# Spectral layers: the feed-forward part one step further back, its activation in the middle of ScalarE's step

### What is the reference?

```python
def _attention(x, aw, ab, pw, pb):
    qkv = (x @ aw + ab).reshape(B, S, H, 3 * HD)
    q, k, v = jnp.split(qkv, 3, axis=-1)
    qk = _hamilton(_to_quaternion(q), _to_quaternion(k))   # x, differences, roll, cos(x)
    qkv_p = _hamilton(qk, _to_quaternion(v))
    f = jnp.fft.fftn(qkv_p.astype(jnp.complex64), axes=(-3, -2))
    out = jnp.fft.ifftn(f * _spectral_filter(S), axes=(-3, -2)).real
    a = out[..., 0] * (1.0 + 0.1 * _modulation(S))
    return a.reshape(B, S, E) @ pw + pb

def _layer(x, p):
    ln1w, ln1b, aw, ab, pw, pb, ln2w, ln2b, fw, fb, mw, mb = p
    x = x + _attention(_layernorm(x, ln1w, ln1b), aw, ab, pw, pb)
    h = _layernorm(x, ln2w, ln2b)
    h = jax.nn.gelu(h @ fw + fb, approximate=False) @ mw + mb
    return x + h
```

### Which lines change?

The feed-forward part of a step works on the sequence three steps back instead of two. On TensorE its hidden layer (`hidden`) moves from between the two products of differences to right behind `turn`, ahead of the frequency product and the projection; the output layer (`out`) moves ahead of the second product of differences. On ScalarE the activation (`gelu`) moves from behind the second differences to right behind `turned`, ahead of `evict`, and the first differences are evicted ahead of `normal_c`. VectorE keeps its order and adds the output of the sequence three steps back. Eight steps of a layer instead of ten are in the hardware loop, and one more step follows the last layer.

```diff
--- before.py
+++ after.py
@@ -2216,14 +2216,14 @@
     for g in range(-3, 0):
         at(g)
     for layer in range(H1.LAYERS):
-        for c in range(2):
+        for c in range(4):
             at(layer * SEQS + c)
-        with eng.Fori(1, SEQS // 2 - 2) as j:
+        with eng.Fori(2, SEQS // 2 - 2) as j:
             for u in range(2):
                 body(Place(layer, j * 2 + u, u))
         for c in range(SEQS - 4, SEQS):
             at(layer * SEQS + c)
-    for g in range(2):
+    for g in range(3):
         at(H1.STEPS + g)
 
 
@@ -2492,7 +2492,7 @@
 
             def back(p):
                 pe.wait_ge(y_add.sem, y_add.at(p.g - 1, 1))
-                pe.wait_ge(m_add.sem, m_add.at(p.g - 2, 1))
+                pe.wait_ge(m_add.sem, m_add.at(max(p.g - 3, -2) if isinstance(p.g, int) else p.g - 3, 1))
                 bias(proj_b, p)
                 pe.wait_ge(filtered.sem, filtered.at(p.g, 1))
                 for t in range(ST):
@@ -2511,7 +2511,7 @@
                     end.then_inc(h_mm.sem, 1)
 
             def out(p):
-                pe.wait_ge(y_add.sem, y_add.at(min(p.g + 1, H1.STEPS - 1) if isinstance(p.g, int) else p.g + 1, 1))
+                pe.wait_ge(y_add.sem, y_add.at(min(p.g + 2, H1.STEPS - 1) if isinstance(p.g, int) else p.g + 2, 1))
                 pe.wait_ge(m_add.sem, m_add.at(p.g - 1, 1))
                 bias(mp_b, p)
                 for b in range(HB):
@@ -2535,28 +2535,27 @@
                           stop=True).then_inc(d_mm.sem, 1)
 
             def body(p):
-                here, ahead, behind = p.real(), p.on(2).real(), p.on(-2).real()
+                here, ahead, behind = p.real(), p.on(2).real(), p.on(-3).real()
                 if p.on(-1).real():
                     back(p.on(-1))
                 if ahead:
                     turn_normal_a(p.on(2))
                 if here:
                     turn(p)
+                if behind:
+                    hidden(p.on(-3))
+                if here:
+                    to_frequencies(p)
                 if ahead:
                     project(p.on(2), 0)
                     project(p.on(2), 1)
-                if here:
-                    to_frequencies(p)
+                    project_differences(p.on(2), 0)
+                if p.on(-2).real():
+                    turn_normal_c(p.on(-2))
                 if behind:
-                    turn_normal_c(p.on(-2))
-                if ahead:
-                    project_differences(p.on(2), 0)
-                if behind:
-                    hidden(p.on(-2))
+                    out(p.on(-3))
                 if ahead:
                     project_differences(p.on(2), 1)
-                if behind:
-                    out(p.on(-2))
 
             steps_of_all_layers(pe, body)
 
@@ -2629,17 +2628,16 @@
                     normal_a(p.on(2))
                 if here:
                     turned(p)
+                if p.on(-3).real():
+                    gelu(p.on(-3))
                 if ahead:
                     evict(p.on(2))
+                    differences(p.on(2), 0)
                 if behind:
                     normal_c(p.on(-2))
                 if ahead:
-                    differences(p.on(2), 0)
                     turns_of(p.on(2))
                     differences(p.on(2), 1)
-                if behind:
-                    gelu(p.on(-2))
-                if ahead:
                     cosines(p.on(2))
 
             steps_of_all_layers(act, body)
@@ -2763,8 +2761,8 @@
                     part_turns(p.on(2))
                 if next_one:
                     components(p.on(1))
-                if p.on(-2).real():
-                    add_gelu(p.on(-2))
+                if p.on(-3).real():
+                    add_gelu(p.on(-3))
                 if next_one:
                     multiply_last(p.on(1))
 
```

### What did one profiled run look like?

The page is one execution under the profiler, slowest core; times in us unless marked ns, Lnnn a source line. Parts: engine busy times, 40 slices in busy tenths (PEclk is TensorE's granted clock), DMA queues, the critical chain, the costliest instruction groups (busy, mean ns, idle before and its releaser), DMA issues. The chain is left out here.

```text
span 3740.9 us, 67125 instructions
## 1 busy us (share of the span) xinstructions
PE 2732.8 (73%) x15772; PEld 2046.5 (55%) x15773; DVE 2262.5 (60%) x7419; ACT 1739.0 (46%) x4688; POOL 1384.7 (37%) x1758
## 2 busy tenths in 40 slices
PE   4777777760688454099688888879688888888878
PEld 2555555550687343088555555555366666666655
DVE  4676677763343455144455555546678888888864
ACT  3555555540233111033255555542477767667642
POOL 2222222225100442600066776751345445454421
PEclk7777777775899675599788898888689989889889
DMA  5000000000111111111100000010000000000000
GB/s 163 1 1 1 1 1 1 1 1 34 38 39 40 27 24 6 45 40 40 44 7 6 7 9 6 7 40 0 1 0 1 1 0 1 0 1 1 0 1 23
DMA packets 74229, 61.55 MB, mean 16 GB/s; under 512 B 11620, under 2 KB 66628, under 8 KB 73511
## 3 DMA queue, kind: packets, MB, share of 16 engines
q1 hardware_dynamic: 65448, 42.00, 3.8%
q0 software_dynamic: 8576, 17.58, 1.9%
HBM read 34.70 MB, written 24.84 MB: 16 GB/s over the span
## 5 line engine op out<-in xcount | busy, mean ns | idle before, releaser
L1896 POOL TENSOR_SCALAR grp_e<-grp_e,grp_inverse 128x256 f32<-128x256 f32 (+1 forms) x512 | 381.9, 764 | 153.6 <-DVE grp_inverse L2114 153.1
L2015 ACT ACTIVATE grp_e<-grp_s_all,grp_low 128x256 f32<-128x256 f32 (+1 forms) x512 | 229.3, 449 | 248.9 <-DVE grp_low L2094 245.8
L2094 DVE CUSTOM_DVE_ANT_0 grp_s_all<-grp_ps_s,grp_table 128x256 f32<-128x256 f32 (+1 forms) x512 | 172.8, 355 | 98.8 <-PE grp_ps_s L1947 75.4
L2520 PE MATMUL spec_ps_y<-spec_mp_w,spec_hT 128*128 128x128 f32 x1024 | 145.3, 300 | 114.1 <-ACT spec_hT L2620 114.1
L682 PE MATMUL moe_ps_n<-ident,moe_row 128*128 128x128 f32 x148 | 45.0, 304 | 250.0 <-DMA moe_row<-slots_in 249.6
L749 DVE TENSOR_TENSOR moe_hiddenT<-moe_silu,moe_ps_b 128x512 f32<-128x512 f32 x146 | 100.3, 687 | 203.8 <-PE moe_ps_b L690 195.3
L2430 POOL TENSOR_TENSOR spec_dT<-spec_xT_a 128x255 f32<-128x255 f32 x64 | 55.1, 860 | 426.4 <-ACT spec_xT_a L2584 426.4
L2520 PEld LDWEIGHTS spec_ps_y<-spec_mp_w,spec_hT 128*128 128x128 f32 x1024 | 130.6, 206 | 139.6 <-ACT spec_hT L2620 138.6
L1109 PE MATMUL mix_ps_t<-ident,mix_p_all 128*128 128x128 f32 x384 | 113.9, 356 | 110.7 <-DVE mix_p_all L1377 110.4
L1947 PE MATMUL grp_ps_s<-grp_xT,grp_qT 64*128 64x256 f32 (+1 forms) x1024 | 172.4, 419 | 30.4 <-DVE grp_low L2094 29.6
L1087 PE MATMUL mix_ps_s<-mix_kx,mix_qT 128*128 128x144 f32 (+1 forms) x532 | 184.4, 440 | 9.4 <-ACT mix_qT L1196 8.6
(11 more groups left out here) (368 smaller groups left out, 8216.0 us busy)
## 6 DMA issues: line engine op xcount, KB each, us to landing
moe_row<-slots_in SPq DMA_DIRECT2D x150, 64.0 KB, 1.8
slots_out<-moe_out SPq DMA_DIRECT2D x144, 64.0 KB, 1.6
slots_in<-zeros SPq DMA_DIRECT2D x1, 4800.0 KB, 18.5
moe_w<-in_moe_w SPq DMA_DIRECT2D x2, 2048.0 KB, 10.2
slots_in<-moe_rows_in,moe_slot_now POOLq DMA_INDIRECT x128, 2.2
out<-x SPq DMA_DIRECT2D x1, 2048.0 KB, 8.7
one_found<-slots_out,one_slot_now POOLq DMA_INDIRECT x76
grp_found<-slots_out,grp_slot_now POOLq DMA_INDIRECT x64
```

The costliest lines, as they stand in the source:

```text
L1896: pool.tensor_scalar(e[:, t, h, 0:keys(t)], e[:, t, h, 0:keys(t)], inverse[:, t, h:h + 1], None, ALU.mult).then_inc(shared.sem, 1)
L2015: act.activation(e[:, t, h, 0:keys(t)], s_all[:, h % 4, 0:keys(t)], ACT.Exp, bias=low[:, t, h:h + 1], scale=-1.0, accum_out=total[:, t, h: ...
L2094: dve.tensor_tensor_reduce(s_all[:, h % 4, 0:keys(t)], ps_s[score_bank(t, h // 2, fronted)][h % 2][:, 0:keys(t)], table[:, h, P * t:P * t ...
L2520: end = pe.matmul(attn_y[:, t, :], hT[:, b, t * P:(t + 1) * P], mp_w[:, p.layer, b, :], start=False, stop=(t == ST - 1 and b == HB - 1), s ...
```

### What were the times without the change?

| | |
|---|---|
| median of three runs | 3730.17 us (3725.27 to 3736.18) |
| profiled execution | 3742.66 us, span 3740.9 us |
| granted TensorE clock, whole span | 0.818 |
| PE busy | 2732.8 us (73%) |
| DVE busy | 2262.5 us (60%) |
| ACT busy | 1739.0 us (46%) |
| POOL busy | 1384.7 us (37%) |

### Did it help?

The kernel now needs 1.4% less time.

The changed kernel took 3677.0 us (median of four runs, 3669.8 to 3687.4) against 3730.1 us before: 53.1 us less, a ratio of 0.9857 with a 95% interval of 0.983 to 0.9885. The prediction had said 3708 us. The profiled execution has a span of 3669.2 us.

A forecast was written before the change was run, and what follows sets the result against it. It took a loop through all engines to bound the 64 spectral steps, VectorE being fullest. From 3730 us, minus 24 for the shorter path, plus 5 for the extra step, with a little for looped steps: 3708 us, range 3655 to 3775.

The forecast's parts named there:

- The full-clock step: ScalarE's path in each spectral step: 2.36 us leave, 1.99 us of hidden layer come ahead; 0.37 us less, 24 over 64 steps.
- VectorE's wait for the output layer: VectorE in the spectral steps: its 144.5 us wait for the output layer's matmuls goes, one for the rounded turns replaces it.
- The clock: Looped spectral steps: eight fewer at 1.55 us more each are worth 12 us, of which none to two thirds was counted.
- The strongest way to the slower side: TensorE's idle time gathers ahead of the attention's output; 20 more clock falls at about 3 us add 60, ending at 3770.
- One more step behind the last layer: After the last layer: one more step, its few matmuls and one activation, costs about 5 us by estimate.

### Why was the prediction right in direction and too small by more than half?

**The outcome and its cause.** The kernel went from 3730.1 to 3677.0 us, where 3708 had been predicted. The change acts in 64 steps, in which TensorE's granted clock falls to its lower level now and then; such a stretch is called a fall here, and a step without one a full-clock step. The main cause of the gain is that the falls cost about half of what they did. In the profiled pair the 63 steps from the first to the last became 62 us shorter: about 24 us because a full-clock step takes 13.40 us instead of 13.78, and the larger part, some 39 us, because less time is lost to falls. Over the 58 steps from the sixth on, the time above full-clock steps was 77.7 us before and 39.0 us after. What falls cost is shown by two runs with three otherwise idle matmuls added to each step: the kernel before took 3679.2 us with them against 3739.0 without, its order untouched, and the changed kernel 3633.5 us, with all steps from the sixth on at the full-clock time. Their 63 steps were 64 us shorter than without the matmuls in the one, which still kept some 13 us of falls, and 41 us shorter in the other.

**The full-clock step: the size came out by luck.** The prediction took 2.36 us (activation and table load) off ScalarE's tail, put 1.99 us (hidden layer) ahead of the projection, and arrived at 0.37 us a step; measured were 0.38. It had set the frequency product against ScalarE's wait for the second differences, as if that wait went. It grew, from 0.51 us in a full-clock step to 0.85, since the output layer's 2.05 us of matmuls now stand ahead of them; the prediction gave that move no cost. With the output layer put back behind the second differences, and all else as changed, that wait vanished, a full-clock step took about 12.75 us and the kernel 3600.5 us, 0.9635 of before where the change has 0.9857. VectorE was then busy 97% of the time: its work is the next limit. With the lag of three steps alone and the old orders, a full-clock step took 13.53 us. So the 0.38 us are 0.25 won by the lag, 0.78 won by the early hidden layer and activation (with what moved beside them), and 0.65 lost to the early output layer. The prediction's 0.37 priced the middle part alone, at half of what it gave; the other two, which it left out, took about 0.40 away.

**VectorE's wait for the output layer: right.** It was to go and a wait for the rounded turns to come in its place: 144.5 us became 9.6, and the wait for the turns rose from 6.6 to 51.1 us.

**The clock: the step that failed.** The prediction tied the long steps to the hardware loop: eight fewer looped steps at 1.55 us each, 12 us at most, of which its sum counted about 3. That price was right for the kernel before: with eight looped steps instead of ten and nothing else it took 3727.9 us against 3739.0, 11 us less. But the changed kernel has undisturbed steps inside the loop too (13.40 us at a granted clock of 1.00), so all 64 steps were at stake. The term came to some 39 us in the profiled pair, three times the most that was allowed for it.

**The strongest way to the slower side did not come.** It was that TensorE's idle time gathers ahead of the attention's output, so that the clock falls in most steps, at about 3 us a fall. The idle time did gather there: the wait for VectorE's add rose from 39.3 to 108.5 us. But in those 58 steps the clock fell 27 times, where it had fallen 25 times before, and a fall cost 1.4 us on average (39.0 / 27), where it had cost 3.1 (77.7 / 25). After the change 31 of the 58 steps had no fall, 13 of the others lost about 0.95 us (13.40 to 14.35), and 8 lost 1.5 us or more.

**Why a fall is cheaper.** The falls were shorter: 116 us in all at the lower level against 164. And each of these us cost less, 0.34 us against 0.47. On these means the shorter falls are worth some 23 us and the lower cost some 16; why they are shorter is not shown. One pair of falls shows how the cost can differ. These lines are from the kernel before, and from the changed kernel at full clock and in a fall:

```profile
2887.85 1.19 PE L2490 MATMUL spec_ps_y<-spec_proj_b,spec_one 1*128 1x256 f32 x2 [0.61 <-DVE spec_y L2739]
```

```profile
2948.18 0.14 PEld L2481 LDWEIGHTS spec_ps_n<-ident,spec_xn_a 128*128 128x128 f32 x1 [0.18 <-ACT spec_xn_a L2576]
...
2960.20 0.95 PE L2490 MATMUL spec_ps_y<-spec_proj_b,spec_one 1*128 1x256 f32 x2 [1.77 <-DVE spec_y L2737]
```

In the kernel before, the transposition of the normalised rows starts 1.71 us behind VectorE's add at full clock (2873.07 to 2874.78) and 2.70 at the low clock (2887.28 to 2889.98). In the changed kernel it is 1.86 us (2946.32 to 2948.18) and 2.37 (2959.73 to 2962.10). At full clock TensorE waits there 0.18 us for ScalarE's rows, and that much of the slow matmuls hides behind the wait. The rest of the difference is mostly that the clock fell only when the first of these matmuls was under way: it took 0.95 us, against 1.19 in the kernel before.

**One more step behind the last layer: not shown.** It was put at plus 5 us. From the last rounding of the turns to the start of the stage's final add it took 42.3 us instead of 48.0, but at a granted clock of 0.96 instead of 0.87, so the step's own price can't be read from it.

**What the lag does by itself.** Three steps back with all orders as before, and with the eight looped steps, gave 3651.0 us, 0.9771 of before. The hidden layer finds its input ready, a full-clock step takes 13.53 us, and the clock hardly falls: the 58 steps lost 9.5 us to falls instead of 77.7. By the 63 steps of the profiles, the lag and the eight looped steps take 89 us off, the early hidden layer and activation 50 more, and the early output layer gives 77 back, about half of it in longer full-clock steps and half in falls.

**What stays open.** Why the clock falls in one order and hardly in another. It isn't the share of time that TensorE is busy: per 100 us that was 86.5 with a granted clock of 0.97 in the changed kernel, and 80.1 at 1.00 with the lag alone. Nor is it the wait of 1.9 us for the activation by itself, which the kernel with the lag alone keeps.

### What carries over to other kernels?

When the granted clock of a stage is below 1.00 and its steps come in two lengths, price every step at both lengths: a change of order can be worth more by the falls it avoids or hides than by the path it shortens, and three idle matmuls in a gap show in one run about how much that is at least. When work is moved to an earlier place in an in-order engine's list, look at what it now stands ahead of, and who waits for that: here 2 us of matmuls ahead of a result on the path cost 77 us in all, more than the 50 us that the rest of the change gained beyond the lag. Try the parts of a change one by one, for one of them may be paying for another.

### What did the runs show of the hardware that was not expected?

Useless TensorE work made the kernel faster by 60 us on the order before (3739.0 to 3679.2) and by some 47 us on the changed order (0.9857 to 0.9731 of the kernel before). The granted clock in the low stretches, 0.53 over 6.8 us and 0.59 over 4.2 us, lies near half, the edges of the stretch included; the clock's record in the traces of the kernel before and the changed one holds 1.00 and 0.50 alone. The Trainium skill, "TensorE: Matmul & The Clock Gate", Part 1, names two levels, 1.2 and 2.4 GHz; the trace agrees with that. In the kernel before, the clock fell after a wait of 1.89 us ahead of the output layer in some steps (matmuls from 2884.75 us) and not in others with the same wait (from 2870.98 us).

The load of ScalarE's function table took 1.28 us each time, behind the second differences in the kernel before (2927.02 us) as in the middle of ScalarE's step after the change (2951.22 us). The Trainium skill, "ScalarE: Activation LUTs", section "What ACT_TABLE_LOAD costs", gives about 1283 ns; the trace agrees.
